# Raw rows turned as they land, centred weights, row scales on evacuation

## The diff under test

`x` is loaded first, with the weights of the products behind its first part. PE turns the raw rows in pairs of tiles as they land, and ACT keeps them in `xnT`. The columns of `wa_s` and `wk_s` are centred (their mean over the rows is taken off), so that a product with raw rows equals the product with rows less their mean; the factor `rstd` of each row is put on when PSUM is read. The node loop has no norming and no turning left. The turning of the edge lists, the checks of their order, the stores of the lists, the split destination scores and the loads of `w1` and `w2` stand between tiles of the node loop, at the tiles named in `STOPS` and `TARGETS`. The key maximum across partitions is taken with PE transposes and a DVE reduction at the end of the loop; the third stage is gone. A gather on GpSimd with nothing depending on it stands in the loop. In the last stage the mixer's query weights are centred too, and `rstd` is put on as the projection is read.

```diff
+        PAIRS = (NT + 1) // 2
+        STOPS = [8, 20, 26, 32, 38]
+        TARGETS = [0, 26, 42, NT]
...
             @block.sync
             def _(sp):
+                def load_x(n):
+                    sp.dma_start(big[:, n * XC:(n + 1) * XC, :],
+                                 x.rearrange("(t p) c -> p t c", p=P)[:, n * XC:(n + 1) * XC, :]).then_inc(S(f"x{n}_in"), 16)
+
+                load_x(0)
+                for o, i in first_wide:
+                    sp.dma_start(o, i).then_inc(S("products_in"), 16)
+                with nc.allow_non_contiguous_dma(reason="small columns"):
+                    for o, i in first_columns:
+                        sp.dma_start(o, i).then_inc(S("products_in"), 16)
+                for n in range(1, 5):
+                    load_x(n)
                 sp.dma_start(ed_i[:, 0:IE], src.rearrange("(k e) -> k e", e=IE)).then_inc(S("edges_in"), 16)
                 sp.dma_start(ed_i[:, IE:2 * IE], dst.rearrange("(k e) -> k e", e=IE)).then_inc(S("edges_in"), 16)
+                for n in range(5, 7):
+                    load_x(n)
                 for o, i in wide:
                     sp.dma_start(o, i).then_inc(S("weights_in"), 16)
...
-                pool.wait_ge(S("order_checked"), 1)
-                then, settle = chain(pool, "pool3")
-                then(pool.partition_all_reduce(bad[:, 3:4], bad[:, 2:3], P, RADD))
-                settle()
...
+                sweep(sp, 0, STOPS[2], 2, 0, store)
+                sp.wait_ge(S("breaks_made"), 1)
+                for h in range(HEADS):
+                    sp.dma_start(brk_d[:, :, h, :], br_f.rearrange("k (g e) -> k g e", g=GI)).then_inc(S("lists_out"), 16)
+                sp.wait_ge(S("dloc_made"), 2)
+                sp.dma_start(dloc_d, dl_b).then_inc(S("lists_out"), 16)
+                store_targets(0)
+                sweep(sp, STOPS[2], TARGETS[2], 0, 0, store)
+                store_targets(1)
+                sp.wait_ge(S("lists_turned"), 6)
+                sp.wait_ge(S("order_checked"), 1)
+                for o, i in later:
+                    sp.dma_start(o, i).then_inc(S("ffn_in"), 16)
+                sweep(sp, TARGETS[2], NT, 0, 0, store)
                 store_hidden(NT - 1, (NT - 1) % 2)
+                store_targets(2)
...
+                pool.wait_ge(S("edges_float"), 2)
+                then(pool.tensor_tensor(rises, d[:, 1:IE], d[:, 0:IE - 1], ALU.subtract))
+                for g in range(GI):
+                    then(pool.tensor_scalar(dl_f[:, g * GE:(g + 1) * GE], d[:, g * GE:(g + 1) * GE],
+                                            d[:, g * GE:g * GE + 1], None, ALU.subtract))
+                settle()
+                pool.memset(mg[:, 0, 0:1], 0.0).then_inc(S("lists_made"), 1)
...
+                pool.indirect_dma_start(out=xs[:, 1, :], out_offset=None, in_=x,
+                                        in_offset=bass.IndirectOffsetOnAxis(ap=iota_ci[:, 0:1], axis=0)
+                                        ).then_inc(S("woken"), 16)
...
-                def first(i, u):
-
-                    if not known_below(i, 2):
-                        dve.wait_ge(S("turned"), i - 1)
-                    V.tensor_scalar(xs[:, u, :], big[:, bass.ds(i, 1), :].rearrange("p a c -> p (a c)"),
-                                    mean[:, bass.ds(i, 1)], rstd[:, bass.ds(i, 1)], ALU.subtract,
-                                    ALU.mult).then_inc(S("normed"), 1)
...
+                stats(0)
+                dve.wait_ge(S("products_in"), n_first)
+                for n in range(2):
...
+                dve.wait_ge(S("columns_summed"), 2)
+                for t in range(CT):
+                    V.scalar_tensor_tensor(wa_s[:, t, :], bank[3][:, 0:WA], -1.0 / C, wa_s[:, t, :], ALU.mult, ALU.add
+                                           ).then_inc(S("weights_ready"), 1)
+                dve.wait_ge(S("columns_summed"), 3)
+                for t in range(CT):
+                    V.scalar_tensor_tensor(wk_s[:, t, :], bank[4][:, 0:C], -1.0 / C, wk_s[:, t, :], ALU.mult, ALU.add
+                                           ).then_inc(S("weights_ready"), 1)
+                stats(3)
+                stats(4)
+                dve.wait_ge(S("edges_in"), 32)
+                for n, to in enumerate((ed_dst, ed_src)):
+                    V.tensor_copy(to, ed_i[:, (1 - n) * IE:(2 - n) * IE]).then_inc(S("edges_float"), 1)
+                stats(5)
+                stats(6)
...
+                def evacuate(i, u):
                     dve.wait_ge(S("feat_done"), i + 1)
                     if not known_below(i, 2):
                         dve.wait_ge(S(f"feat_out{u}"), 8 * (i - u))
-                    V.tensor_copy(feat[:, u, 0:AW], bank[2 + u][:, 0:AW]).then_inc(S("feat_made"), 1)
-                    V.tensor_copy(adst_s[:, bass.ds(i, 1), :].rearrange("p a h -> p (a h)"),
-                                  bank[2 + u][:, AW:AW + HEADS]).then_inc(S("adst_made"), 1)
+                    V.tensor_scalar(feat[:, u, 0:AW], bank[2 + u][:, 0:AW], rstd[:, bass.ds(i, 1)], None, ALU.mult
+                                    ).then_inc(S("feat_made"), 1)
+                    V.tensor_scalar(adst_s[:, bass.ds(i, 1), :].rearrange("p a h -> p (a h)"), bank[2 + u][:, AW:AW + HEADS],
+                                    rstd[:, bass.ds(i, 1)], None, ALU.mult).then_inc(S("adst_made"), 1)
                     if not known_below(i, 2):
                         dve.wait_ge(S("hid_made"), i - 1)
                     V.scalar_tensor_tensor(sc[:, u, 0:GH], bank[2 + u][:, gate_cols], rstd2[:, bass.ds(i, 1)],
                                            b1row[:, :], ALU.mult, ALU.add).then_inc(S("hid_asked"), 1)
...
+                    if not known_below(i, 1):
+                        maximum(i - 1)
...
+                def split_targets(n):
+                    lo, hi = TARGETS[n], TARGETS[n + 1]
+                    dve.wait_ge(S("adst_made"), hi)
+                    for s in range(3):
+                        part = adst_p[:, lo:hi, s * HEADS:(s + 1) * HEADS]
+                        V.tensor_copy(part, adst_s[:, lo:hi, :]).then_inc(S("adst_split"), 1)
+                        if s < 2:
+                            dve.wait_ge(S("adst_split"), 3 * n + s + 1)
+                            then(V.tensor_tensor(adst_s[:, lo:hi, :], adst_s[:, lo:hi, :], part, ALU.subtract))
+                            settle()
...
+                sweep(dve, 0, STOPS[1], 2, 0, evacuate)
+                dve.wait_ge(S("lists_made"), 1)
+                for c in range(2):
+                    V.tensor_copy(dl_b.rearrange("k (c n j p) -> k c n j p", c=2, n=NB, j=TG)[:, c, :, :, :],
+                                  dl_f.rearrange("k (n c p j) -> k c n j p", c=2, n=NB, j=TG)[:, c, :, :, :]
+                                  ).then_inc(S("dloc_made"), 1)
+                sweep(dve, STOPS[1], STOPS[2], 0, 0, evacuate)
+                split_targets(0)
+                dve.wait_ge(S("lists_turned"), 6)
+                V.tensor_scalar(br_f, br_f, LOWEST, None, ALU.mult).then_inc(S("breaks_made"), 1)
+                sweep(dve, STOPS[2], STOPS[3], 0, 0, evacuate)
+                dve.wait_ge(S("lists_made"), 3)
+                then(V.tensor_reduce(bad[0:NI, 0:1], rises, AX_X, ALU.add))
+                then(V.tensor_reduce(bad[0:1, 1:2], g_viol, AX_X, ALU.add))
+                settle()
...
+                sweep(dve, STOPS[4], TARGETS[2], 0, 0, evacuate)
+                split_targets(1)
+                sweep(dve, TARGETS[2], NT, 0, 0, evacuate)
+                split_targets(2)
+                maximum(NT - 1)
+                dve.wait_ge(S("max_across"), 2)
+                then(V.tensor_reduce(mg[:, 1, 2:2 + CT], bank[0][:, 0:C].rearrange("p (t n) -> p t n", t=CT), AX_X, ALU.max))
+                settle()
+                for t in range(CT):
+                    V.tensor_scalar(sc[:, 0, t * P:(t + 1) * P], ones[:, :], mg[:, 1, 2 + t:3 + t], None, ALU.mult
+                                    ).then_inc(S("max_spread"), 1)
+                dve.wait_ge(S("max_across"), 3)
+                then(V.tensor_copy(cmax, bank[1][:, 0:C]))
...
+                def keep_pair(p):
+                    n = min(2, NT - 2 * p)
+                    act.wait_ge(S("turned"), p + 1)
+                    A.activation(xnT[:, 2 * p:2 * p + n, :].rearrange("p a c -> p (a c)"), bank[p % 2][:, 0:n * C],
                                  ACT.Copy).then_inc(S("xnT_kept"), 1)
 
+                for p in range(PAIRS):
+                    keep_pair(p)
+                for n in range(2):
+                    act.wait_ge(S("root_asked"), n + 1)
+                    e = xs[:, 0, 192:192 + NT]
+                    A.activation(e, e, ACT.Sqrt).then_inc(S("root_made"), 1)
+                act.wait_ge(S("rstd_kept"), 1)
...
+                                 ACT.Identity, bias=padneg[:, bass.ds(i, 1)], scale=rstd[:, bass.ds(i, 1)]
+                                 ).then_inc(S("keys_kept"), 1)
...
```

(168 more changed lines are left out.)

297 lines of the change are left out of this document (95 added, 202 removed).

## The computation

```python
xn = _layernorm(x, axis=-1)                       # (x - m) / sqrt(v + eps), row by row
# graph attention
h = (xn @ W).reshape(-1, H, DOUT)
a_src = jnp.einsum('nhd,hd->nh', h, att_src)
a_dst = jnp.einsum('nhd,hd->nh', h, att_dst)
e = jax.nn.leaky_relu(a_src[src] + a_dst[dst], NEG_SLOPE)
# softmax of e over the edges of each dst, then a sum of alpha * h[src] over them
# mixer
qkv = (xn @ Wqkv).reshape(b, n, 3, h, d)
k = jax.nn.softmax(k, axis=1)                     # over all nodes
context = jnp.einsum('bnhd,bnhv->bhdv', k, v)
out = jnp.einsum('bnhd,bhdv->bnhv', q, context).reshape(b, n, c)
hgate = gelu(_layernorm2(xn) @ Wg1 + bg1)
return out * sigmoid(hgate @ Wg2 + bg2) @ Wproj + bproj
```

## The kernel as it stood

| | |
|---|---|
| median of three runs | 1401.59 us |
| profiled execution, its own time | 1399.39 us |
| profiled execution, span | 1397.5 us |
| PE busy | 1055.5 us (76%) |
| PEld (weight loads) busy | 830.5 us (59%) |
| DVE busy | 1081.2 us (77%) |
| ACT busy | 560.7 us (40%) |
| GpSimd (POOL) busy | 843.1 us (60%) |
| largest group: gather of `feat_d`, 832 issues, busy | 818.0 us |

### One profiled run, no edit

The page is one execution under the profiler, slowest core; times in us unless marked ns, Lnnn a source line. Parts: engine busy times, 40 slices in busy tenths (PEclk is TensorE's granted clock), DMA queues, the critical chain, the costliest instruction groups (busy, mean ns, idle before and its releaser), DMA issues. The chain is left out here.

```text
span 1397.5 us, 27080 instructions
## 1 busy us (share of the span) xinstructions
PE 1055.5 (76%) x6567; PEld 830.5 (59%) x6567; DVE 1081.2 (77%) x2779; ACT 560.7 (40%) x1347; POOL 843.1 (60%) x872
## 2 busy tenths in 40 slices
PE   1499946664788788788888888877888888888860
PEld 1377634442476667666666766766666676676740
DVE  7888736656788788778878887878887878888567
ACT  2244433330254444445435444444534534444530
POOL 5000047775777777777777777777777777774000
PEclk9999978886699999899989998999999989999975
DMA  9555576554556555555555555555555555554105
GB/s 267 164 191 192 183 124 179 157 163 115 149 147 159 155 149 150 154 156 152 153 157 150 151 157 154 144 153 153 149 152 154 153 145 163 150 151 113 34 0 184
DMA packets 165933, 210.65 MB, mean 151 GB/s; under 512 B 51115, under 2 KB 130539, under 8 KB 165791
## 3 DMA queue, kind: packets, MB, share of 16 engines
q0 software_dynamic: 39936, 110.81, 30.3%
q1 hardware_dynamic: 125959, 99.41, 24.3%
HBM read 165.80 MB, written 44.30 MB: 150 GB/s over the span
## 5 line engine op out<-in xcount | busy, mean ns | idle before, releaser
L652 POOL DMA_INDIRECT ring<-feat_d,idx x832 | 818.0, 983 | 279.8 <-issue 251.9
L1538 PE MATMUL bank<-ring,hot 128*64 128x265 f32 x1664 | 221.7, 413 | 61.6 <-DVE ring L1164 61.6
L1566 PEld LDWEIGHTS bank<-late,w_s 128*128 128x128 f32 x1568 | 241.2, 239 | 9.3 <-ACT late L1393 3.5
L1566 PE MATMUL bank<-late,w_s 128*128 128x128 f32 x1568 | 243.1, 321 | 2.8 <-ACT late L1393 2.8
L1164 DVE TENSOR_TENSOR ring<-ring,bank 128x1024 f32<-128x1024 f32 x208 | 239.9, 1216 | 1.8 <-ACT bank L1353 1.8
L1538 PEld LDWEIGHTS bank<-ring,hot 128*64 128x64 f32 x1664 | 123.1, 144 | 145.4 <-issue 70.8
L1517 PE MATMUL bank<-w_s,hT 128*128 128x256 f32 x784 | 185.9, 390 | 3.7 <-ACT hT L1400 3.7
L1517 PEld LDWEIGHTS bank<-w_s,hT 128*128 128x128 f32 x784 | 146.9, 193 | 22.7 <-ACT hT L1400 4.3
L1353 ACT ACTIVATE bank<-diff 128x64 f32<-128x64 f32 x52 | 11.8, 228 | 330.5 <-DVE diff L1151 330.5
L1496 PE MATMUL bank<-ident,lk 128*16 128x128 f32 x208 | 44.3, 355 | 116.5 <-DVE lk L1127 103.8
L1372 ACT ACTIVATE wout<-bank 128x265 f32<-128x265 f32 x104 | 40.9, 393 | 175.6 <-PE bank L1538 169.5
(11 more groups left out here) (231 smaller groups left out, 1693.8 us busy)
## 6 DMA issues: line engine op xcount, KB each, us to landing
parts_d<-wout SPq DMA_DIRECT2D x208, 66.2 KB
lists<-dloc_d SPq DMA_DIRECT2D x104, 128.0 KB
ring<-feat_d,idx POOLq DMA_INDIRECT x832
parts_d<-hot SPq DMA_DIRECT2D x50, 265.0 KB, 2.6
parts<-parts_d SPq DMA_DIRECT2D x49, 265.0 KB
xs<-in_x SPq DMA_DIRECT2D x74, 128.0 KB, 3.0
feat_d<-parts SPq DMA_DIRECT2D x49, 130.0 KB, 2.5
big<-in_x SPq DMA_DIRECT2D x7, 896.0 KB, 11.2
```

Source lines behind the costliest of these rows:

```text
L652: pool.indirect_dma_start(out=ring[:, u * TI + q, 0:AW], out_offset=None, in_=feat_d, in_offset=bass.IndirectOffsetOnAxis(ap=idx[:, u, q:q ...
L1538: mm = T.matmul(bank[2 + n][c * WIN:(c + 1) * WIN, 0:SW], hot[:, q, :], ring[:, u * TI + q, 0:SW], start=(j == 0), stop=(j == TG - 1))
L1566: mm = T.matmul(bank[6 + m // 4][:, (m % 4) * P:(m % 4 + 1) * P], w1_s[:, t, m * P:(m + 1) * P], xn2T[:, t * P:(t + 1) * P], start=(t == 0 ...
```

## Forecast, written ahead of the run

PE was taken to bound the node loop. Start 19 us, transposes 11 and behind the loop 5, less 16 given back, make 19 us faster: 1382 us, 8 times in 10 between 1369 and 1393 us.

## Measured

The edit cost 0.77% of the run time.

The changed kernel took 1412.11 us (median of 10 runs, 1406.07 to 1414.53) beside 1401.13 us for the kernel before in the same rounds: a ratio of 1.0077 (95% interval 1.0058 to 1.0095). It is 11 us slower, where 19 us faster was forecast. The profiled execution has a span of 1410.2 us, against 1397.5.

The account below looks back on a forecast made before the run.

Parts of the forecast that it names:

- The dropped transposes: Node loop on PE: two transposes hold 0.22 us of each 2.30 us tile; without them 49 tiles take about 11 us less.
- The give-back of 16 us: Node loop: list turnings on PE 6.4 us, break stores on SyncE 6.37 us, ACT copies, DVE insertions; 16 us lost.
- The earlier start: Ahead of the loop: x loaded first, turned during statistics; first evacuation at about 41 us instead of 60.16, 19 us earlier.
- The way to be slower that was named: Score and list stores on SyncE's queue stall loop over 40 us, statistics end no earlier; about 1406 us; slower 0.05.
- Behind the loop: Loop end to first gather: the third stage falls away, about 20 us becomes some 15 us, 5 us less.
- The last stage: After the node loop: starts 19 us earlier and is hardly changed, so the end moves with it.

## Review

### Why the prediction was wrong

The forecast was 1382 us, 19 us faster: a start 19 us earlier, 11 us from the dropped transposes, 5 us behind the loop, and 16 us given back to work put between the tiles. The kernel became 11 us slower. The main cause is that give-back: with the transfers and list turnings put into it the node loop grew from 109.9 to 137.9 us, where about 115 us was forecast (109.9 less 11, plus 16). The second cause is the start, 8.2 us earlier instead of 19.

- **The dropped transposes: right.** A tile went from 2.30 to 2.08 us wherever nothing else was in the way.
- **The give-back of 16 us: the step that failed. It came to 39 us** (137.9 less the 99.3 that 109.9 less 48 x 0.22 leaves). Three list turnings on PE were priced at 6.4 us, which is what they take (2.12 us one), and the four stores of breaks at 6.37 us of issuing; they took 5.72. That feature stores stand behind them was seen, but not how long. Feature stores have two buffers and share SyncE's queue: at tile 26 breaks, destinations, scores and zeros kept it busy for 13.9 us before the next feature store went out, and that store landed 6.5 us later, so DVE waited 16.9 us and PE stood 14.5. At tile 42 the next scores and the loads of `w1` and `w2`, which the sum did not price, made them wait 13.0 and 11.2 us. Moving one kind of transfer out at a time took off the loop 10.2 us (lists, one run), 5.9 us (scores, one run) and 5.4 us (`w1` and `w2`).
- **It is the sum of the transfers, not the length of one.** With the weights loaded later and the rest cut into a piece for each tile the long stops vanished, and still the loop took 131.0 us, against 132.5 with the weights alone moved. While the pieces of breaks went out SyncE was issuing for 23.1 of 25.1 us, with the DMA engines 0.75 busy; while those of scores did, it was issuing for 11 of 21 us, with a DMA share of 1.07. So the one issuing queue and the DMA engines set the pace in turn. That the long issues are themselves held up by the DMA engines is possible; no run put the lists on another engine's queue.
- **What a stop does to PE was missing.** After 14.5 us of standing PE came back at 1.2 GHz instead of 2.4 (granted clock 0.50), and the next tile took 4.10 us instead of 2.08. The two stops together cost 4 us in this way.
- **The earlier start: mechanism right, size off by 11 us.** x lands early and the statistics end at 33 us. But GpSimd's list work, which before ran ahead of the root (the chain of short DVE operations from variances to `rstd`), now runs beside it, and the chain took 18.8 us. With GpSimd held back until the first feature tile was read it took 7.5 us, and the first evacuation stood at 42.5 us, where 41 was forecast.
- **The way to be slower that was named** was a loop stalled by over 40 us and statistics that end no earlier than before. It had the right places, stores on SyncE's one queue and GpSimd beside DVE, but not their form: PE stood 25.7 us, and the statistics did end early; it was the root behind them that GpSimd slowed. With a chance of 0.05 for any slowdown it was given too little weight.
- **Behind the loop: better than forecast.** 9.8 us were won instead of 5. Before, the store of all scores behind the loop (13.2 us) filled the DMA engines just as the last stage loaded its first rows; putting the scores behind the loop again raised the stretch from the last feature tile to the first context product from 11.2 to 19.4 us (one run).
- **The last stage: right.** It ran nearly as before (1209.2 us from the first context product to the end, against 1206.5), and its shift by 10 us came out at the end.

With the two causes eased together (weights later, the transfers in pieces, GpSimd held back) the kernel took 1398.46 us beside 1403.99 us, a ratio of 0.9968 (0.9942 to 0.9994): faster, but far from the forecast, as the loop still took 131.6 us. The first half of the loop, with a DMA share of 0.55, may have room for part of these transfers; this was not tried, as the lists are not turned so early.

### What to carry to other kernels

Before transfers are moved into a loop bound by another engine, look at the stretch of the loop where they will stand, and count two things: the time that the issuing engine has left in each tile (here 0.83 of 2.08 us, and a piece of breaks took 0.9 to issue) and the time that the DMA engines have left. The DMA share alone would not have warned of the breaks, and narrow rows are to be counted by the time that they take to land, not by their bytes. A two-buffer store turns every long transfer issued ahead of it into a stop of the engine that fills the buffers; cutting that transfer removed the stop here, not its cost. And a chain of short dependent operations is a bad neighbour for long GpSimd passes: the whole chain stands still while one link is held up.

### What the hardware showed that was not expected

- DVE beside GpSimd: with two inputs in SBUF, 49 columns took 3.61 and 3.67 us where 0.21 us is usual, and in the run with GpSimd held back the maximum over 256 columns took 3.40 and 3.61 us instead of 0.41. All four started within 0.5 us of the start of a GpSimd pass. The Trainium skill, "GPSIMD Engine Reference", section 1 Specifications, says that GpSimd shares its SBUF interfaces with VectorE and contends with instructions that have two SBUF inputs or run in a two-port mode. The trace agrees for these four. But another operation with two inputs, late in the second pass, kept its 0.21 us, and two `tensor_scalar` with one tensor input took 1.69 and 1.44 us instead of 0.19; whether these ran in a two-port mode no row shows.
- Issuing as a limit: the four stores of breaks (416 KB each) kept SyncE issuing for 5.72 us in the loop, and for 5.67 us when they were moved behind it, where only the last tile's stores stood ahead of them (one run).
- Narrow rows: the 147 KB of scores, in rows of 24 bytes, took 13.2 us to land in the kernel before, while 130 KB of features in rows of 1040 bytes took 2.5 us. The Trainium skill, "DMA: Bandwidth & Descriptors", section Specifications, puts the least size for full rate at 512 bytes. The trace agrees in direction; the size at which it sets in was not run.
- An early first gather is worth little. In the last stage it came 0.7 us after the stage's first load instead of 7.3 (198.66 against 197.92 us, before 190.80 against 183.50). But the gathers wait for the context work later on: number 97 came 9.8 us later than in the kernel before, just as the first context product came 10.0 us later.
